# Last stage of a decoder layer: GpSimd's power and shift of the closing norm moved and reordered, and the final waits moved to SyncE

**Profiler page.** One profiled execution on the slowest core, in us unless ns is written; L12 is line 12 of the kernel. 1 busy time (PEld: TensorE's weight loads), 2 busy tenths in 40 slices (PEclk: granted clock), 3 DMA queues, 4 the chain that ended last, 5 costly groups with the idle time before them and its releaser, 6 DMA issues. The chain is left out here.

```text
span 382.6 us, 7549 instructions
## 1 busy us (share of the span) xinstructions
PE 296.1 (77%) x2358; PEld 229.6 (60%) x2359; DVE 266.3 (70%) x655; ACT 181.2 (47%) x368; POOL 217.5 (57%) x184
## 2 busy tenths in 40 slices
PE   2305499999999999999998987430799999998800
PEld 2104156767567775677665766320699989898700
DVE  1795358789799899898999797633157767767610
ACT  1400337477466764766645724120346656565510
POOL 3602316949578798888887666543004555665561
PEclk9955889999999999999999998655589999999965
DMA  6700120110202003000000000003736666666100
GB/s 198 301 1 2 55 83 1 39 46 2 84 2 84 28 2 98 14 30 30 0 9 23 0 30 0 30 28 93 199 80 180 178 164 180 177 165 174 58 20 0
DMA packets 20102, 27.59 MB, mean 72 GB/s; under 512 B 4033, under 2 KB 10581, under 8 KB 19942
## 3 DMA queue, kind: packets, MB, share of 16 engines
q1 hardware_dynamic: 17094, 22.61, 21.0%
q0 software_dynamic: 2400, 4.30, 3.4%
q10 hardware_dynamic: 576, 0.27, 0.2%
HBM read 22.33 MB, written 5.29 MB: 72 GB/s over the span
## 5 line engine op out<-in xcount | busy, mean ns | idle before, releaser
L1058 POOL TENSOR_TENSOR E<-E,re 128x1024 f32<-128x1024 f32 x31 | 72.8, 2366 | 10.0 <-DVE re L850 10.0
L394 PE MATMUL ps<-E,cst 128*128 128x128 f32 x512 | 65.7, 282 | 5.0 <-ACT E L558 5.0
L394 PEld LDWEIGHTS ps<-E,cst 128*128 128x128 f32 x512 | 60.8, 195 | 10.7 <-ACT E L558 8.0
L516 PE MATMUL ps<-xrT,w1t 128*128 128x128 f32 x312 | 45.7, 293 | 5.1 <-ACT xrT L694 2.6
L558 ACT ACTIVATE E<-E 128x1024 f32<-128x1024 f32 x32 | 33.8, 1055 | 33.0 <-DVE E L840 33.0
L1144 POOL DMA_INDIRECT out<-ot,tix x39 | 38.9, 998 | 12.7 <-issue 10.1
L516 PEld LDWEIGHTS ps<-xrT,w1t 128*128 128x128 f32 x312 | 41.0, 205 | 8.0 <-issue 4.5
L534 PE MATMUL ps<-w2s,hT 128*128 x312 | 44.5, 287 | 0.2 <-ACT hT L709 0.2
L1008 DVE TENSOR_TENSOR hp<-ps,w1t 128x512 f32<-128x512 f32 x39 | 27.0, 691 | 20.5 <-PE ps L516 19.9
L1108 POOL DMA_INDIRECT expert_lists<-x,idx x32 | 32.4, 1013 | 12.9 <-issue 8.3
L840 DVE TENSOR_TENSOR E<-ps,mx 128x1024 f32<-128x1024 f32 x32 | 39.1, 1223 | 0.9
(11 more groups left out here) (173 smaller groups left out, 523.0 us busy)
## 6 DMA issues: line engine op xcount, KB each, us to landing
w1t<-in_w1b SPq DMA_DIRECT2D x39, 258.0 KB, 2.8
xr<-expert_lists SPq DMA_DIRECT2D x39, 65.0 KB, 2.0
xt<-in_x_t SPq DMA_DIRECT2D x8, 256.0 KB, 3.5
xk<-in_x_tok SPq DMA_DIRECT2D x8, 256.0 KB, 3.8
ct_in<-in_ctx_t SPq DMA_DIRECT2D x8, 256.0 KB, 3.0
w2s<-in_w SPq DMA_DIRECT2D x1, 2048.0 KB, 9.6
out<-ot,tix POOLq DMA_INDIRECT x39, 2.4
expert_lists<-x,idx POOLq DMA_INDIRECT x32, 2.4
```

The costliest lines, as they stand in the source:

```text
L394: last = mm(ps[:, 2 * (j % 2), 0:P], ident, E[:, j, h, :], start=(h == 0), stop=(h == H - 1))
L516: last = mm(ps[:, 1 + s, c * P:(c + 1) * P], w1t[:, slot, c * P:(c + 1) * P], xrT[:, s, :], start=True, stop=True)
L1058: G.tensor_tensor(E[:, j, :, :], E[:, j, :, :], re[:, j % 2, :].unsqueeze(1).to_broadcast([P, H, P]), ALU.mult).then_inc(S["attn_ready"], 1)
```

**Timings so far.**

| what | us |
|---|---|
| median of 3 runs (lowest to highest) | 383.61 (381.75 to 384.12) |
| the profiled execution's own time | 384.5 |
| its span | 382.6 |
| PE busy | 296.1 (77%) |
| DVE busy | 266.3 (70%) |
| POOL busy | 217.5 (57%) |
| ACT busy | 181.2 (47%) |
| POOL, the 39 indirect stores (L1144), mean of one | 0.998 |
| POOL, the 13 powers (L1133), mean of one | 0.885 |

**Computes.**

```python
def _layernorm(x, axis=-1, eps=1e-05):
    m = jnp.mean(x, axis=axis, keepdims=True)
    v = jnp.var(x, axis=axis, keepdims=True)
    return (x - m) / jnp.sqrt(v + eps)

def _L0_ffn_ref(hidden_states, w_red, wg, w1, b1, w2, b2):
    x = hidden_states.reshape(-1, c)
    red = x @ w_red
    wg_n = wg / jnp.maximum(jnp.linalg.norm(wg, axis=1, keepdims=True), 0.0001)
    logits = red @ wg_n.T
    gates = jax.nn.softmax(logits, axis=1)
    idx = jnp.argmax(gates, axis=1)
    scores = jnp.take_along_axis(gates, idx[:, None], axis=1)
    h = jax.nn.gelu(jnp.einsum('td,edf->etf', x, w1) + b1[:, None, :], approximate=False)
    y = jnp.einsum('etf,efd->etd', h, w2) + b2[:, None, :]
    out = jnp.take_along_axis(y, idx[None, :, None], axis=0)[0]
    return (out * scores).reshape(b, t, c)

x = _layernorm(x + attn(x))
x = _layernorm(x + xattn(x, ctx_1024))
x = _layernorm(x + _L0_ffn_ref(x, ...))
```

**Patch.** The power's helper on GpSimd now also forms the shift, after a wait on its own power; VectorE no longer does. From group 12 on, GpSimd first waits for ScalarE's normalized tiles, stores two of them, does power and shift, and then stores the third. All stores of the written-out groups also wait for `ids_kept`. SyncE waits at its end for `bias_back` and for the final stores; GpSimd's sixteen waits at its end are gone.

```diff
@@ SyncE, end
             group(NG - 1, NG // 2, 0)
+            sp.wait_ge(S["bias_back"], 32)
+            for slot in range(NX):
+                sp.wait_ge(final_out[slot], 16 * ((NG + (slot < GT)) // 2))
@@ VectorE, group
-                    if s == 0 and (not whole or n >= 2):
-
-                        dve.wait_ge(S["rstd3"], n - 1)
-                        lo, hi = par * GT, par * GT + GT
-                        V.tensor_tensor(nb3[:, lo:hi], mv3[:, 0, lo:hi], rs3[:, lo:hi],
-                                        ALU.mult).then_inc(S["shift3"], 1)
@@ GpSimd, group
                         if not whole:
                             pool.wait_ge(S["out_ready"], (n - 1) * GT)
+                            pool.wait_ge(S["ids_kept"], n - 1)
                         G.tensor_tensor(rs3[:, lo:lo + GT], ve3[:, lo:lo + GT], mh[:, 0:GT],
                                         ALU.pow).then_inc(S["rstd3"], 1)
-
-                if not whole or n < NG:
-                    power()
-                if not whole or 2 <= n:
-
+                        pool.wait_ge(S["rstd3"], n)
+                        G.tensor_tensor(nb3[:, lo:lo + GT], mv3[:, 0, lo:lo + GT], rs3[:, lo:lo + GT],
+                                        ALU.mult).then_inc(S["shift3"], 1)
+
+                def emit(*steps):
                     if whole:
-                        pool.wait_ge(S["out_ready"], (n - 1) * GT)
-                    for s in range(GT):
+                        pool.wait_ge(S["ids_kept"], n - 1)
+                    for s in steps:
                         slot = par * GT + s
                         G.indirect_dma_start(
                             out=out, out_offset=bass.IndirectOffsetOnAxis(ap=tix[:, slot:slot + 1], axis=0),
                             in_=ot[:, slot, :], in_offset=None, bounds_check=TOK - 1,
                             oob_is_err=False).then_inc(final_out[slot], 16)
-                if whole and n >= NG:
+
+                if whole and n >= NG - 1:
+                    pool.wait_ge(S["out_ready"], (n - 1) * GT)
+                    emit(0, 1)
                     power()
+                    emit(2)
+                else:
+                    power()
+                    if not whole or 2 <= n:
+                        if whole:
+                            pool.wait_ge(S["out_ready"], (n - 1) * GT)
+                        emit(0, 1, 2)
 
             schedule2(pool, group)
-            for slot in range(NX):
-                pool.wait_ge(final_out[slot], 16 * ((NG + (slot < GT)) // 2))
-            for n, q in enumerate(rows_out):
-                pool.wait_ge(q, 16 * (UN // 2 + n // UB))
-            pool.wait_ge(S["pads_out"], 16 * NE)
-            pool.wait_ge(S["bias_back"], 32)
```

**Effect.** New time over old: 1.0124, so slower.

The changed kernel took 389.13 us (median; 385.62 to 390.34), the kernel before 384.12 us beside it. The ratio is 1.0124, with a 95% interval of 1.0092 to 1.0156: slower by 5 us, outside the range that was given. The execution that was profiled is the quickest of the changed kernel's (385.62 us), so its trace shows the loss at its smallest: its span is 1.2 us longer than that of the trace before.

The account below looks back on a forecast made before the run. TensorE was taken to pace the loop and GpSimd to set the end; about 0.1 us from reordering, 0.5 to 1 us from the final waits and at most a few tenths in the loop led to 382.7 us, range 380.7 to 384.4.

Parts of the forecast that it names:

- The bound of the loop: In the loop, VectorE loses a short instruction and TensorE sets the pace; change of at most a few tenths.
- The delay of the stores: In the loop, the shift on GpSimd makes the stores start about 0.5 us later.
- rival outcome: In the loop, late stores make VectorE's copy wait for landings and hold up TensorE; 385.0 us, over 1% slower 0.04.
- strongest way to slower: In the loop, VectorE's copy waits for landings of later stores, TensorE behind it; 0.2 us in each of ten groups, 385.0 us.
- The end: Last groups: GpSimd's stores and last power set the end; some 7.9 us follow the last store to the span's end.
- the new order a wash: Last groups: one store moved behind the last power, but ScalarE-to-store delay also in groups 12 and 13; gain 0.1 us.
- the 1.2 us that the prediction read: At the end, landing takes about 1.2 us beyond the last store's own row, at the median 2.4 from issue.
- the final waits on SyncE: At the end, seven waits on SyncE replace sixteen on GpSimd, whose finish then overlaps the landing; gain 0.5 to 1 us.

**Why the prediction was wrong: the loop had 0.4 us to spare, and the shift took 0.6.**

**Main cause.** The shift on GpSimd makes the stores of each group start about 0.6 us later; VectorE's copy of the token numbers, which must wait until the stores that use the same slots have landed, then comes late, and TensorE's next tile hangs behind that copy. In the changed kernel's quickest execution, from 290 to 356 us, the waits of that copy grew from 0.7 to 3.3 us and TensorE's waits for the rows behind it from 1.5 to 4.3 us, while ten groups took 3.2 us longer than before.

The wait was also taken away directly, in the changed kernel with its loop over groups written out. As it is, that kernel took 389.6 us (390.6 with its longest run counted); with the copied numbers in columns of their own, and so without that wait, 380.2 us. The stores start as late behind their power in both. Without the wait every group lasted 6.4 to 6.5 us, as did the first two groups of the kernel before (6.41 and 6.48 us), so nothing else that the shift might cost shows there. The 9.4 us between the two are not the price in the changed kernel itself, where the copy waited less (3.3 us in four waits, against 7.6 us in five).

**The bound of the loop was named wrongly.** This is the step that failed. The prediction said that TensorE sets the loop's pace and that the loop changes by a few tenths at most; it changed by 3.2 us in the quickest execution. The timeline of before had the numbers against it:

```profile
325.61 0.88 POOL L1133 TENSOR_TENSOR rs<-ve,mh 128x3 f32<-128x3 f32 x1 [2.06 <-DVE ve L815]
326.69 1.04 POOL L1144 DMA_INDIRECT out<-ot,tix  x1 [0.20 <-issue]
...
329.32 0.98 POOL L1144 DMA_INDIRECT out<-ot,tix  x1 [0.30 <-issue]
...
332.13 0.17 DVE L1029 COPY tix<-tnew 128x3 uint32<-128x3 uint32 x1
```

The third store starts at 329.32 and took 2.3 us to land, so it has landed at 331.6, and the copy of token numbers that needs this starts at 332.13. That is 0.5 us of slack. In the nine groups from the third power to the eleventh of that trace the slack was 0.4 us at the median: 0.1 to 0.6 us in seven, 1.2 us in one, and none in the last, whose landing took 3.1 us and let the copy wait 0.7 us. The first to the eleventh power then took 70.2 us instead of 67.0 in the changed kernel's quickest execution, and 75.0 with the shift alone, where GpSimd forms the shift and all else is as before (that kernel took 394.1 us, against 384.0).

**The delay of the stores was sized about right, and used as a side remark.** The prediction put it at 0.5 us, but only in its rival outcome. Measured, the first store of a group starts 0.80 to 0.89 us behind the end of the power in the changed kernel, instead of 0.20, so 0.6 to 0.7 us later. The shift itself is only 0.20 us; the rest is some 0.1 us between power and shift and a gap ahead of the store of 0.54 to 0.62 us instead of 0.20. Why that gap grew was not tried. An idle operation of the same size at the same place, with the shift still on VectorE, cost 6.1 us (390.1 us), and the same operation behind the stores cost nothing (384.1 us, against 384.0 before): GpSimd's added work is not the matter, and the shift's new engine is not the main one.

**The price of a missed landing was too low.** The prediction had the mechanism as its strongest way to slower, at 0.2 us in each of ten groups, for 385.0 us (by its own terms the sum is 382.7 plus 2.0, so 384.7), and gave a loss of over 1% a chance of 0.04. Measured, ten groups lost 0.3 us each in the changed kernel's quickest execution, 0.5 with the idle operation and 0.8 with the shift alone. The waits are fewer and larger: with the shift alone the copy waited four times in the loop for 1.15 to 1.68 us, for 6.0 us in all. They are longer than the delay of the stores, since the landings that were waited for took 3.3 to 3.7 us there, and those of the third stores in the groups between 2.6 to 2.7 us. And a wait grows: in one group of that kernel the copy waited 1.55 us, TensorE idled 1.80 us, and afterwards its granted clock was 0.63 and then 0.50 (the lower of its two levels, 1.2 GHz) for some 4 us, in which eight products took 1.70 and 2.02 us instead of about 1.1. The group lasted 9.7 us (powers at 328.58 and 338.29) instead of about 6.7. The Trainium skill, "TensorE: Matmul & The Clock Gate", Part 1, section "What's actually happening", says that the slow clock is the resting state and that activity releases it. This trace agrees as far as it goes: the clock fell after the idle time, TensorE then worked on without a pause, and the clock was 0.99 again from 334.40 us on.

**Landings of one size differ.** The Trainium skill, "DMA: Bandwidth & Descriptors", section "Anatomy of one DMA — SWDGE (gpsimd) path", gives such a DMA a fixed part of about 2.0 us, whatever its size, and puts most of it down to the confirmation that the last byte has landed. The shortest of the 39 stores took 2.1 us in every trace, which agrees; but the median was 2.4 to 2.8 us and the longest 3.7 to 4.8, all for stores of one size, and it is the long ones that stop the loop.

**The end was forecast well.** The prediction took 0.80 us between ScalarE's end and a store that had waited for it; in the changed kernel it was 0.79 us in all three last groups. It called the new order a wash (0.1 us). From ScalarE's end in group 12 to the first store of the last three tiles it took 12.2 us before and 11.8 us both in the changed kernel and with the shift left on VectorE, so the order gave 0.4 us. (In the changed kernel the stretch from the eleventh power to the last store's end was 1.2 us shorter; the other 0.8 us lie mostly ahead of ScalarE's end in group 12, and are not of the order.) A landing reaches 1.4 us beyond the store's own row at the median (2.4 less 0.98), not the 1.2 us that the prediction read. It put the final waits on SyncE at 0.5 to 1 us; they gave 1.4 us (last store's end to the end of the span 6.4 to 6.5 us in every kernel that has them, 7.9 in every kernel without). Order and final waits alone took 382.7 us against 384.0 (ratio 0.9975, interval 0.9950 to 1.0000). The times alone barely show this gain; the traces show it, and it is small beside what the loop lost.

**What stays open.** The shift alone cost 10.1 us, more than the idle operation (6.1 us) at the same delay, and more than the whole change (5.0 us) even when the 1.3 us that order and final waits bring are counted. Spells of the lower clock of some 4 us stand in these groups of the shift alone (two) and of the written-out changed kernel (one), but not of the changed kernel or the kernel with the idle operation ahead of the stores. With the shift alone the two groups with such a spell lasted 9.7 and 9.8 us, and two with a wait but no spell 8.2 and 7.8 us. By these rows I estimate the two spells at 3 to 4 us, about the 3.4 us by which ten groups took longer with the shift alone (75.0 us) than with the idle operation (71.6 us). Since each kernel has one trace and the times of one kernel spread by up to 6 us, this is not shown by an experiment. What makes some landings long was not tried.

**What to carry to other kernels.**

Before adding a short operation ahead of a store, follow the buffer of the store forward: who overwrites what it reads, does that one wait for the landing, and how many tenths of a microsecond lie between the landing and that wait. An operation of 0.2 us that an engine has ample time for can cost many times its length if it sits in such a circle (6.1 us over the whole kernel here), so put it behind the stores, or give the small tile (here 12 bytes for each partition and group) enough columns that nobody waits. Final waits were worth 1.4 us here when they went to an engine that has nothing else to do at the end, and the waits for older transfers were left out.

**What the runs showed of the hardware that was not expected.**

- With an operation of 0.20 us put between a power and an indirect store on GpSimd, the store came 0.63 us later: the gap ahead of it grew as well, from 0.20 to about 0.55 us.
- After idle times of 1.80 and 1.86 us in the kernel with the shift alone, and of 2.54 us in the written-out changed kernel, TensorE's granted clock fell to 0.50 (half of its full clock) for some 4 us, and in the first of these eight products took 2.02 us instead of 1.11. After an idle time of 1.89 us in the same kernel as the first two, and after 1.66 us in the changed kernel, it stayed at 1.00. So the length of the idle time alone does not tell which one is followed by such a spell.
- Sixteen waits at GpSimd's end instead of seven at SyncE's were worth 1.4 us, in the same amount in all traces: 6.4 to 6.5 us behind the last store in the four with SyncE's, 7.9 in the four with GpSimd's. How much of this is the number of waits and how much the engine was not separated.
- Copies of token numbers without a wait, with the loop written out, brought 380.2 us, 5 us less than the kernel before, with a power every 6.42 us instead of every 6.70. The circle does not seem to have cost the kernel before anything in these groups: its powers are 6.35 to 6.6 us apart in the four written-out groups, 7.4 us in the first of the loop and 6.7 to 6.8 us in the rest of it, and the copy waited in none of the ten (its wait of 0.7 us comes behind the eleventh power). So the 2.8 us by which the ten groups were shorter go with the loop that was written out, and the final waits give another 1.4 us. The kernel before with nothing but its loop written out was not run.
